# A ten-product Newton-Schulz kernel: two centrings move to another engine, the orders of all engines change, and the last batch ends in halves

## What was changed

- VectorE makes a_n of the first two batches of step 0 only; ScalarE makes those of the 3rd and 4th.
- The last batch of the last step is cut into halves of two matrices: T5 in two instructions, y5 in two banks with a signal after each half, the addition to x and the store in two parts each.
- The orders of all five engines and the bank of nearly every use are written anew. In the opening the transposes of batches 0 and 1 of x stand together after `mean_product(0)`, and the filling transposes stand elsewhere (32 as before). Some loads and stores change places.

The products, their number and all tile sizes but those of the last batch stay the same. The core of the diff (the rest reorders the same calls in the later steps):

```diff
@@ -44,59 +44,59 @@
...
-        ("xt", 0, 0, 1), ("mean", 0, 0, 6), ("sq", 0, 0, 6), ("mean", 1, 0, 5), ("sq", 1, 0, 3), ("aa", 0, 0, 6),
-        ("xt", 0, 1, 0), ("xt", 0, 2, 4), ("pn", 0, 0, 5), ("xt", 0, 3, 3), ("mean", 2, 0, 2), ("pp1", 0, 0, 5), ("aa", 0, 1, 6),
...
-        ("y5", 7, 2, 3), ("y5", 7, 3, 0),
+        ("mean", 0, 0, 5), ("xt", 0, 0, 0), ("xt", 0, 1, 6), ("sq", 0, 0, 2), ("mean", 1, 0, 3), ("sq", 1, 0, 3),
+        ("aa", 0, 0, 5), ("xt", 0, 2, 1), ("xt", 0, 3, 4), ("pn", 0, 0, 0), ("mean", 2, 0, 2), ("aa", 0, 1, 5), ("pp1", 0, 0, 0),
...
+        ("v", 7, 1, 0), ("w4", 7, 0, 1), ("pp2", 7, 3, 2), ("v", 7, 2, 5), ("w4", 7, 1, 3), ("y4", 7, 2, 0), ("w4", 7, 2, 4),
+        ("y5", 7, 0, 5), ("v", 7, 3, 2), ("y5", 7, 1, 6), ("y4", 7, 3, 7), ("w4", 7, 3, 2), ("y5", 7, 2, 6), ("y5", 7, 3, 5),
+        ("y5_half", 7, 3, 1),
...
+        t5_half, y5_half_ps, last_half_ready = sem("t5_half"), sem("y5_half_ps"), sem("last_half_ready")
...
-        DVE_MAKES = ((0, 0), (0, 1), (0, 2), (0, 3),)
+        DVE_MAKES = ((0, 0), (0, 1),)
...
+        def half_slices(b):
+            return (slice(b * BATCH_MATS, b * BATCH_MATS + 2), slice(b * BATCH_MATS + 2, (b + 1) * BATCH_MATS))
...
+            def store_halves(s, b):
+                first, second = half_slices(b)
+                sp.wait_ge(last_half_ready, 1)
+                sp.dma_start(out[s, :, first], x_sb[:, s % SLOTS, first]).then_inc(out_stored[s % SLOTS], 16)
+                sp.wait_ge(last_out_ready, b + 1)
+                sp.dma_start(out[s, :, second], x_sb[:, s % SLOTS, second]).then_inc(out_stored[s % SLOTS], 16)
...
-            store(7, 1)
-            store(7, 0)
-            for b in range(2, 4):
-                store(7, b)
+            store(7, 2)
+            store_halves(7, 3)
             for slot in range(SLOTS):
-                sp.wait_ge(out_stored[slot], 16 * BATCHES * len(range(slot, STEPS, SLOTS)))
+                sp.wait_ge(out_stored[slot], 16 * (BATCHES * len(range(slot, STEPS, SLOTS)) + (slot == last % SLOTS)))
 
         @block.gpsimd
         def _(pool):
...
             roots(0)
             roots(1)
-            for b in range(3):
+            for b in range(2):
                 make_a_t(0, b)
-            y2_copy(0, 0)
+            make_a_n(0, 2)
+            make_a_t(0, 2)
             roots(2)
             make_a_t(0, 3)
+            y2_copy(0, 0)
+            make_a_n(0, 3)
             w_copy(0, 0)
             make_a_t(1, 0)
             wt_copy(0, 0)
-            make_a_n(1, 0)
+            for b in range(2):
+                make_a_n(1, b)
             y2_copy(0, 1)
-            make_a_n(1, 1)
-            make_a_t(1, 1)
+            for b in range(1, 3):
+                make_a_t(1, b)
...
+            def t5_halves(s, b):
+                dve.wait_ge(w4_ps, done(s, b))
+                dve.wait_ge(y4_ps, done(s, b))
+                first, second = half_slices(b)
+                nc.vector.scalar_tensor_tensor(q_n[:, first], bank_of("w4", s, b)[:, 0:2], -0.5 / W4_SCALE, on_batch(eye_15)[:, 0:2],
+                                               ALU.mult, ALU.add).then_inc(t5_half, 1)
+                nc.vector.scalar_tensor_tensor(q_n[:, second], bank_of("w4", s, b)[:, 2:4], -0.5 / W4_SCALE, on_batch(eye_15)[:, 2:4],
+                                               ALU.mult, ALU.add).then_inc(t5_ready, 1)
+
+            def out_halves(s, b):
+                for half, kind in enumerate(("y5", "y5_half")):
+                    if half:
+                        dve.wait_ge(y5_ps, done(s, b))
+                    else:
+                        dve.wait_ge(y5_half_ps, 1)
+                        dve.wait_ge(*out_at(s // 2, SMALLS_OUT))
+                    for i in (2 * half, 2 * half + 1):
+                        m = b * BATCH_MATS + i
+                        ins = nc.vector.scalar_tensor_tensor(x_sb[:, s % SLOTS, m], bank_of(kind, s, b)[:, i], out_scale[:, s, m:m + 1],
+                                                             x_sb[:, s % SLOTS, m], ALU.mult, ALU.add)
+                    ins.then_inc(last_out_ready if half else last_half_ready, 1)
...
                 statistics(1, g)
             for k in range(3):
                 scales(0, k)
-            for k in range(1, 3):
-                means(1, k)
+            means(1, 1)
             scales(0, 3)
-            statistics(1, 2)
+            means(1, 2)
             scales(0, 4)
             for k in range(3, 5):
                 means(1, k)
-            for k in range(5, 7):
-                scales(0, k)
+            scales(0, 5)
+            means(1, 5)
+            scales(0, 6)
+            statistics(1, 2)
+            scales(0, 7)
+            make_a_n(0, 0)
+            for k in range(3):
+                scales(1, k)
             statistics(1, 3)
-            scales(0, 7)
-            means(1, 5)
+            scales(1, 3)
             statistics(1, 4)
-            make_a_n(0, 0)
-            for k in range(4):
-                scales(1, k)
+            scales(1, 4)
             statistics(1, 5)
-            scales(1, 4)
-            statistics(1, 6)
             for k in range(5, 7):
                 scales(1, k)
+            statistics(1, 6)
+            scales(1, 7)
+            statistics(1, 7)
             p_from_banks(0, 0)
-            statistics(1, 7)
-            scales(1, 7)
-            statistics(2, 0)
             means(2, 0)
+            make_a_n(0, 1)
             pn_from_banks(0, 0)
-            for b in range(1, 3):
-                make_a_n(0, b)
+            for k in range(1, 6):
+                means(2, k)
...
+            q_from_banks(7, 1)
+            for b in range(2, 4):
+                p2n_from_banks(7, b)
+            q_from_banks(7, 2)
+            for b in range(2):
+                t5_from_banks(7, b)
             q_from_banks(7, 3)
-            t5_from_banks(7, 1)
-            out_from_banks(7, 0)
             t5_from_banks(7, 2)
-            out_from_banks(7, 1)
-            t5_from_banks(7, 3)
-            for b in range(2, 4):
+            for b in range(2):
                 out_from_banks(7, b)
+            t5_halves(7, 3)
+            out_from_banks(7, 2)
+            out_halves(7, 3)
...
+            def y5_halves(s, b):
+                into, into_2 = claim("y5", s, b), claim("y5_half", s, b)
+                pe.wait_ge(y4_ready, done(s, b))
+                pe.wait_ge(t5_half, 1)
+                for i, m in enumerate(mm(b)):
+                    if i == 2:
+                        ins.then_inc(y5_half_ps, 1)
+                        pe.wait_ge(t5_ready, done(s, b))
+                    ins = nc.tensor.matmul((into, into_2)[i // 2][:, i], y4_t[:, m], q_n[:, m], start=True, stop=True)
+                ins.then_inc(y5_ps, 1)
...
-            keep_warm(12)
-            xt(0, 0)
+            keep_warm(15)
             mean_product(0)
-            keep_warm(4)
+            for b in range(2):
+                xt(0, b)
             sq_product(0)
             keep_warm(1)
             mean_product(1)
-            keep_warm(6)
+            keep_warm(4)
             sq_product(1)
-            keep_warm(6)
+            keep_warm(3)
             aa(0, 0)
-            for b in range(1, 3):
+            for b in range(2, 4):
                 xt(0, b)
-            keep_warm(1)
+            keep_warm(9)
             pn(0, 0)
-            xt(0, 3)
             mean_product(2)
-            keep_warm(2)
+            aa(0, 1)
             pp1(0, 0)
-            for b in range(1, 3):
-                aa(0, b)
+            sq_product(2)
+            aa(0, 2)
             y2(0, 0)
-            pn(0, 1)
-            sq_product(2)
-            pn(0, 2)
+            for b in range(1, 3):
+                pn(0, b)
             w2(0, 0)
...
             y4(7, 2)
             w4(7, 2)
+            y5(7, 0)
             v(7, 3)
             y5(7, 1)
             y4(7, 3)
             w4(7, 3)
-            for b in range(2, 4):
-                y5(7, b)
+            y5(7, 2)
+            y5_halves(7, 3)
...
```

More of the change, by code:

```diff
@@ L428, in _ @@
             store(1, 0)
-            load_t(4, 3)
+            store(1, 2)
             store(1, 1)
             move_p2(2)
+            store(1, 3)
+            load(6, 0)
+            load_t(5, 0)
             for b in range(2, 4):
-                store(1, b)
-            for b in range(2):
                 load_t(5, b)
-            for b in range(2):
-                load(6, b)
-            load_t(5, 2)
+            load(6, 1)
             load(6, 3)
+            load_t(5, 1)
             load(6, 2)
@@ L602, in _ @@
-            x_plus_y5_over(1, 2)
-            p2_square(2, 0)
+            x_plus_y5(1, 0)
+            for b in range(2, 4):
+                a_shift(3, b)
+            a_shift_over(3, 3)
+            p_square(3, 3)
+            x_plus_y5(1, 1)
+            w_shift(2, 0)
+            x_plus_y5(1, 2)
+            w_shift(2, 1)
             x_plus_y5(1, 3)
             x_plus_y5_over(1, 3)
```

(574 more changed lines are left out.)

1020 lines of the change are left out of this document (396 added, 624 removed), and 98 rows, old and new, of the table W4_SCALE.

## The program it belongs to

```python
def _gn(v, G=16, eps=1e-5):
    g = v.reshape(B_, G, C_ // G, H_, W_)
    m = jnp.mean(g, axis=(2, 3, 4), keepdims=True)
    s = jnp.var(g, axis=(2, 3, 4), keepdims=True)
    return ((g - m) / jnp.sqrt(s + eps)).reshape(v.shape)

# A = _gn(x), x is (32, 32, 128, 128) float32
A2 = A.reshape(b_s * c, n_c, n_c)
normA = jnp.sqrt(jnp.sum(A2 * A2, axis=(1, 2)))
Y = A2 / normA[:, None, None]
Z = jnp.broadcast_to(I, A2.shape)
for _ in range(5):
    T = 0.5 * (3.0 * I - jnp.matmul(Z, Y))
    Y = jnp.matmul(Y, T)
    Z = jnp.matmul(T, Z)
sA = Y * jnp.sqrt(normA)[:, None, None]
return x + sA.reshape(b_s, c, n_c, n_c)
```

## Where the time went without the edit

| | before |
| --- | --- |
| time, median of 2 runs | 329.64 us (328.13 and 331.16) |
| the profiled execution: its time | 329.77 us |
| the profiled execution: span of the slowest core | 328.2 us (cores 321.7 to 328.2) |
| granted TensorE clock, by core | 0.982 to 1.000 |
| TensorE matmul busy | 313.4 us, 95% |
| VectorE busy | 218.6 us, 67% |
| ScalarE busy | 231.0 us, 70% |
| GpSimd busy | 177.0 us, 54% |
| ScalarE busy from 48 to 56 us | 8.00 us of 8 |
| chain of waits, by engine | TensorE 79%, DMA 8%, sync queue 6%, issue 3%, VectorE 2% |

### One profiled run, no edit

How to read it: one execution, slowest core, us unless ns; L and a number is a source line. 1 busy time by engine, 2 the same in 40 slices (tenths; PEclk the granted TensorE clock), 3 DMA queues, 4 the chain that set the end, 5 groups by cost and what they waited for, 6 DMA issues and landing times.

```text
span 328.2 us, 9588 instructions; the slowest of 8 cores (321.7 to 328.2 us)
## 1 busy us (share of the span) xinstructions
PE 313.4 (95%) x2724; PEld 309.8 (94%) x2724; DVE 218.6 (67%) x517; ACT 231.0 (70%) x555; POOL 177.0 (54%) x146
## 2 busy tenths in 40 slices
PE   4699989999999999999999989999999999999994
PEld 4599979999999999999999989999999999999993
DVE  2789888985757867883778657773767366534544
ACT  1048799859798799649998698849996726771530
POOL 0023414187585378883776456787865388514600
PEclk9999999999999999999999999999999999999999
DMA  5981805044358443774637543343321352044353
GB/s 126 296 178 42 161 5 148 15 105 108 82 160 227 110 128 110 200 195 98 94 102 176 165 104 84 97 121 91 74 65 26 98 137 67 14 117 133 96 159 131
DMA packets 23090, 38.12 MB, mean 116 GB/s; under 512 B 4736, under 2 KB 4736, under 8 KB 23040
## 3 DMA queue, kind: packets, MB, share of 16 engines
q1 hardware_dynamic: 23040, 37.51, 44.4%
HBM read 15.73 MB, written 8.39 MB: 73 GB/s over the span
## 4 chain that ended last, share of the span: by engine, by line
PE 79%; DMA 8%; SPq 6%; issue 3%; DVE 2%; ACT 0%; DVEq 0%; ACTq 0%
PE bank L1778 68%; PE bank L1792 7%; SPq L363 4%; DMA x_sb<-x 3%; DMA a_t<-x_t 3%; PE bank L1773 2%; SPq L350 2%; DMA out<-x_sb 1%; DVE p_t L1227 1%; DMA w_t<-blocks_w 1%; PE bank L1871 1%; PE bank L1769 0%; SPq L355 0%; ACT a_t L741 0%; DVE blocks_p L1258 0%
## 5 line engine op out<-in xcount | busy, mean ns | idle before, releaser
L515 POOL TENSOR_TENSOR p_n<-blocks_p,eye_sum 32x512 f32<-32x512 f32 x48 | 60.8, 1266 | 51.9 <-DVE blocks_p L1258 41.5
L1778 PE MATMUL bank<-p_n,p_t 128*128 128x128 f32 x512 | 67.0, 276 | 0.6 <-ACT w_t L762 0.3
L1778 PEld LDWEIGHTS bank<-p_n,p_t 128*128 128x128 f32 x512 | 61.7, 192 | 1.1 <-issue 1.1
L503 POOL TENSOR_TENSOR a_n<-a_n,eye_shift 128x512 f32<-128x512 f32 x32 | 40.4, 1273 | 40.9 <-PE bank L1792 38.6
L542 POOL TENSOR_TENSOR x_sb<-x_sb,y_t 128x512 f32<-128x512 f32 x28 | 35.5, 1274 | 26.4 <-ACT y_t L780 24.9
L741 ACT ACTIVATE a_t<-a_t,a_bias,a_scale 128x128 f32<-128x128 f32 x112 | 45.7, 491 | 3.1 <-DMA a_t<-x_t 2.1
L503 POOL TENSOR_TENSOR w_n<-w_n,eye_shift 128x512 f32<-128x512 f32 x32 | 40.3, 1275 | 13.7 <-PE bank L1778 12.5
L729 ACT ACTIVATE a_n<-x_sb,a_bias,a_scale 128x128 f32<-128x128 f32 x112 | 46.0, 492 | 0.1
L780 ACT ACTIVATE y_t<-bank,out_scale 128x128 f32<-128x128 f32 x112 | 31.5, 370 | 12.7 <-PE bank L1778 12.4
L1227 DVE TENSOR_TENSOR p_t<-w_t,bank 128x512 f32<-128x512 f32 x32 | 21.5, 676 | 21.3 <-PE bank L1778 20.6
L1778 PE MATMUL bank<-q_n,y_t 128*128 128x128 f32 x256 | 34.2, 276 | 0.7 <-DVE q_n L1246 0.7
(11 more groups left out here) (74 smaller groups left out, 542.0 us busy)
## 6 DMA issues: line engine op xcount, KB each, us to landing
x_sb<-x SPq DMA_DIRECT2D x32, 256.0 KB, 7.4
out<-x_sb SPq DMA_DIRECT2D x32, 256.0 KB, 3.1
p_n<-blocks_p SPq DMA_DIRECT2D x120, 64.0 KB, 2.0
a_t<-x_t SPq DMA_DIRECT2D x28, 256.0 KB, 4.4
w_t<-blocks_w SPq DMA_DIRECT2D x84, 64.0 KB, 2.0
```

The source lines that it names most:

```text
L503: return nc.gpsimd.tensor_tensor(tile[:, bs(b)], tile[:, bs(b)], on_batch(eyes), ALU.add)
L515: return nc.gpsimd.tensor_tensor(dst[rows, i], blocks_p[rows, i], eyes[rows, rows].unsqueeze(1).broadcast_to([SQUARE, STEP_MATS, SQUARE]), ...
L1778: ins = nc.tensor.matmul(into[:, i], lhs_t(m), rhs(m), start=True, stop=True)
```

## Forecast, written ahead of the run

The prediction took TensorE, busy 95% of the span, to bound the kernel. From 329.6 us it subtracted 1.0 (new order), 0.5 (opening) and 0.8 (ending) to reach 327.3 us, range 324.3 to 330.6.

## On the chip

Slower: a run takes 0.69% more time than it did.

| | before | after |
| --- | --- | --- |
| time, median | 329.9 us (26 runs) | 333.5 us (27 runs) |
| ratio after / before | | 1.0069, 95% interval 1.0043 to 1.0095 |
| profiled execution: span of the slowest core | 328.2 us | 329.0 us |
| mean span of the 8 cores | 324.6 us | 326.3 us |
| TensorE's last product, mean of the cores | 320.3 us | 320.8 us |

The medians hold slow executions too (one die disturbed, or over 1.5% above the fastest of the kernel: ten of the 27 after), which the ratio leaves out; the ratio is what counts, and whether the change itself makes such executions more frequent is not shown. The change costs 0.69%, about 2.3 us. I had forecast 327.3 us, 0.7% less.

The account below looks back on a forecast made before the run.

Parts of the forecast that it names:

- the last store: Store that ends the kernel: took 3.0 us for 256 KB; half of that was estimated to take 0.5 us less.
- The new orders of the middle: TensorE's losses between products behind the opening: a new order wins some and can lose as much elsewhere; 1.0 us gain booked.
- the waits of before: TensorE's named waits behind the opening, before the change: 1.2 us for a copy of the first step, 0.9 us for moved squares.
- The opening: ScalarE takes eight a_n matrices from VectorE, mostly filling its 2.68 us hole; TensorE gets first-step products sooner: 0.5 us gain.
- The way to the slow side that I named: Steps 0 and 1: ScalarE late with every copy because of 3.3 us of added work, TensorE waiting for it: 332 us.
- The ending in halves: End of the kernel: no 0.23 us wait for q_n, last eviction about 0.3 us sooner, last store 0.5 us less; together 0.8 us.
- The last addition: Last eviction on VectorE, 1.13 us: to end about 0.3 us sooner, its first half no longer waiting for all four products.

## Looking back

### Why the prediction was wrong

I forecast 327.3 us, a gain of 2.3 us; measured was a ratio of 1.0069 (1.0043 to 1.0095), a loss of 2.3 us. The time lies above the range too.

**The main cause is a step that the prediction did not have: the new order of the final stores.** The sync engine issues in order, and the change puts the store of the last finished batch of step 6 at the head of the final run of stores. It waits 15.4 us, everything behind it waits with it, and the DMA engines go from 2 GB/s (295 to 305 us) to 212 GB/s (315 to 325 us), so that the store that ends the kernel is caught in a queue: 5.43 us pass from the last product to the end, 4.28 before. Moving this one store back in the changed kernel, behind eight others, brought the ratio from 1.0069 to 1.0023 (0.9992 to 1.0055), which is loose as a size, as the intervals overlap; moving it to the front in the kernel before, with nothing else changed, cost 1.29% (0.82 to 1.76%) and made the same stretch 8.65 us. I had priced the last store at 3.0 us for 256 KB and half a microsecond less for half, as if it were alone in the queue, although the diff rewrites the order of the stores ahead of it. The Trainium skill, "DMA: Bandwidth & Descriptors", section "Anatomy of one DMA — SWDGE (gpsimd) path", says that DMA engines don't wait on semaphores; the wait happens on the issuing sequencer before dispatch. The trace agrees: one waiting store left all 16 engines idle for 10 us with finished batches at hand.

**The new orders of the middle: forecast a gain of 1.0 us, and it was a loss.** With that store moved back the change still stands at 1.0023, and the halved ending alone at 0.9988, so the new orders together are worth about +0.35%, some 1.1 us slower; the two intervals together allow 0.4% to each side, so zero is just inside. The profiles say the same: in the mean of the cores TensorE's last product ends at 320.0 to 320.7 us in the three kernels with the old orders (mean 320.3) and at 320.6 to 322.3 us in the four with the new ones (mean 321.4). Counting the instructions that TensorE has started (mean of the cores and of these profiles) shows where: the new orders are 7.1 instructions ahead at 72 us (535.0 against 527.9), 2.6 behind at 150 us (1218.6 and 1221.2), and 11.9 behind at 250 us (2090.4 against 2102.3), at 0.11 us each a loss of 2.1 us from 72 to 250 us. It is not one wait: removing the longest of them, 1.64 us before T5 on one core, by moving two statistics of step 7 behind it, left the ratio at 1.0076 (1.0039 to 1.0114), and waits of 1.4 us for a_t and of 1.7 and 2.1 us for moved squares came up elsewhere. Which of the reordered calls bring the small waits was not tried. The error was to take the waits of before (1.2 and 0.9 us) as something that a new order removes, with nothing in the trace to say that it would not make others. They were those of the slowest core, too: its waits of over 0.15 us from 24 to 312 us sum to 3.0 us, those of the other seven to 0.3 to 1.2 us, so there was little to win.

**The opening: forecast a gain of 0.5 us, and it came.** ScalarE took the eight centrings, its hole shrank from 2.68 to 1.12 us, and at 24 us TensorE was nearly 5 instructions ahead in the mean of the same profiles (105.6 against 100.9), which is 0.5 us. This gain was gone by 150 us. The way to the slow side that I named, ScalarE late in steps 0 and 1 and TensorE waiting for it, did not happen: from 24 to 310 us TensorE waits for ScalarE on no core of the changed kernel's profile, and before 24 us for 0.24 and 0.19 us on two. With the two statistics moved, three cores waited 0.8 to 1.4 us for ScalarE near 104 us, which is later than the steps that I meant.

**The ending in halves: forecast 0.8 us, 0.2 to 0.3 us came.** The wait of 0.23 us for T5 went, as foreseen. The last addition was to end 0.3 us sooner; it ends 1.45 us after the last product where it ended 1.30 us after it, because VectorE adds batch 2 (1.13 us) until after both halves are ready. That leaves 0.23 - 0.15 = 0.08 us (with the halves alone it ends 1.36 us after it, which leaves 0.17 us). With the halves alone the last store takes 2.42 us from the end of its issue to the end of the span, and the whole one took 2.58 us: 0.16 us less, not 0.5 us, for half of the bytes. Alone, the halves gave a ratio of 0.9988 (0.9965 to 1.0010), 0.4 us with zero inside the interval.

The granted TensorE clock of the cores was lower in the profile after (0.980 to 1.000) than before (0.982 to 1.000), and on more cores. This is not the cause: up to TensorE's last product the lower level stands in the opening only, and the cores with a mean near 1.000 are those whose clock record begins later, as the last section shows. In the mean of the cores the full clock is recorded without a break from 18.2 us on, in both profiles.

### What to carry to other kernels

When a change rewrites orders, price the queue that issues the transfers as you would an engine: for each store ask when its data is ready, and look whether one that is ready late stands ahead of many that are ready early. A store whose data comes last belongs last, since one such line moved the time by 1.3% here with TensorE 95% busy throughout. Cutting the last piece in two helps only if the engine that finishes it is free when the first half arrives.

### What the runs showed of the hardware

**The two cores of a pair do not get their first data at the same time.** In the first 8 us of the kernel before, cores 0, 3, 5 and 6 received 164 to 173 GB/s and cores 1, 2, 4 and 7, their neighbours in the pairs 0/1, 2/3, 4/5 and 6/7, 121 to 125 GB/s. These four ended last in their pairs (327.1, 325.1, 325.3 and 328.2 us against 322.7, 321.7, 322.3 and 323.9 us). In the changed kernel's profile it was cores 0, 2, 4 and 6 that received less (121 to 134 GB/s against 169 to 180) and ended last in their pairs, and they are the four cores with a wait of 1.4 to 2.7 us for x in the middle; so which core of a pair falls behind differs between executions. The Trainium skill, "HBM Reference", section "Specifications (TRN2)", says that the two cores of a domain share its bandwidth. That fits a loss on one core of each pair, but the trace does not show it to be the reason: the windows run from each core's own start, and a core that starts after its neighbour would look the same. Since the time is that of the slowest core, it is that of the unlucky one.

**A granted clock of 1.00 in the opening can be a stretch without a record.** Windows (here TensorE alone: length, busy us and instructions, granted clock, DMA share, GB/s) and timeline of the changed kernel, first core 1, then core 2, then core 5:

```profile
6.00:8.00 2.00, 1.28 (x10) 1.00 0.94 239
...
6.44 1.07 PE L1810 MATMUL bank<-eye,x_sb 128*128 128x128 f32 x8
```

```profile
12.00:16.00 4.00, 3.21 (x14) 0.50 0.75 155
...
12.07 1.09 PE L1919 MATMUL bank<-eye 128*128 128x128 f32 x4
18.77 1.15 PE L1919 MATMUL bank<-eye 128*128 128x128 f32 x9
```

```profile
8.00:12.00 4.00, 3.33 (x16) 1.00 0.92 194
...
9.91 1.09 PE L1919 MATMUL bank<-eye 128*128 128x128 f32 x4
16.71 1.15 PE L1919 MATMUL bank<-eye 128*128 128x128 f32 x9
```

Where there is a record, the pace follows it: a transpose takes 0.13 us on core 1 at 1.00 (2.4 GHz) and 0.27 us on core 2 at 0.50 (1.2 GHz), and 0.13 us again from 18.77 us on, where core 2's record turns to 1.00 (at 18.73 us), after TensorE had worked without a break since 15.26 us. On core 5 four transposes take 1.09 us under a printed 1.00. Its clock record begins only at 16.70 us, and the view counts what has no record as full; the pace doubles just there, so before it the pace is that of 1.2 GHz. So a mean clock of 0.980 need not mean a slower opening than one near 1.000.

**A wait of TensorE in the middle can cost its clock as well.** Timeline and window of TensorE on core 0, in the changed kernel with its blocking store moved back:

```profile
186.24 1.13 PE L1815 MATMUL bank<-q_n,v_t 128*128 128x128 f32 x8 [2.21 <-DVE q_n L1266]
...
188.75 1.91 PE L1815 MATMUL bank<-q_n,y_t 128*128 128x128 f32 x8
...
188.00:191.00 3.00, 3.00 (x16) 0.50 0.57 166
```

Behind the wait the granted clock is 0.50 from 187.8 to 191.2 us, and eight matmul instructions take 1.91 us where they take 1.06 at 1.00. By an estimate this adds 1.7 us, half of the 3.4 us at 0.50, to the wait's own 2.21 us. A wait of 2.08 us near 200 us did the same on one core of the kernel with that store and two statistics moved back; one of 2.03 us on core 4 of the run shown did not.
